# Column sums of w_proj: the weight as the stationary operand, six moving columns, a spread by diagonals

## What was changed

"crow" before: for each of the two rows, 8 blocks of the hidden dimension and 3 parts, one matmul with a single column of `lnv_parts` as the stationary operand and 256 columns of `proj_t` as the moving one, 48 in all; the rows arise on partition 0, VectorE copies them, and "csum" spreads them to all partitions by a matmul with one row of ones.

"crow" after: a 128x128 block of `proj_t` is the stationary operand, and the six columns of `lnv_parts` (3 parts, 2 vectors) move; 2 halves of the output and 8 blocks make 16 matmuls. Output column index now lies on the partitions. VectorE adds the three parts (a reduction to 128x4), and multiplies the identity by each of the four columns, which gives four 128x128 diagonal matrices in `mean_term`, a buffer that is first used for its own purpose later. "csum" multiplies a 128x128 matrix of ones by the diagonals, 256 columns twice, which sums over the partitions and leaves each row on all of them. The places of "crow", "csum" and VectorE's steps in their lists stay.

```diff
-        crow = sb("crow", [1, 2 * D], fp32)
+        ccol = sb("ccol", [P, KD, 2], fp32)
...
             def copy_row():
                 dve.wait_ge(*at(0, crow_done, 1))
-                v.tensor_copy(crow[:], slot[0, "crow", 0][0:1, :]).then_inc(*sig(crow_copied))
+                link_pre(v.tensor_reduce(ccol[:], slot[0, "crow", 0][:, 0:6 * KD].rearrange("p (h a c) -> p h c a", h=KD, c=2),
+                                         AX.X, ALU.add))
+
+                for c in range(2):
+                    for h in range(KD):
+                        last = v.tensor_scalar(mean_term[:, c, h * P:(h + 1) * P], ident[:], ccol[:, h, c:c + 1], None, ALU.mult)
+                last.then_inc(*sig(crow_copied))
...
                     pe.wait_ge(ln_split_ready, 1)
                     pe.wait_ge(ternary_ready[1], 1)
-                    for c in range(2):
-                        i = 0
+                    for h in range(KD):
                         for k in range(NH):
-                            for part in range(3):
-                                last = mm(ps[0:1, c * D:(c + 1) * D], lnv_parts[:, part, c, k:k + 1], proj_t[:, k],
-                                          start=(i == 0), stop=(i == 3 * NH - 1))
-                                i += 1
+                            last = mm(ps[:, h * 6:(h + 1) * 6], proj_t[:, k, h * P:(h + 1) * P],
+                                      lnv_parts[:, :, :, k], start=(k == 0), stop=(k == NH - 1))
                     last.then_inc(*sig(crow_done))
                 elif kind == "csum":
                     pe.wait_ge(*at(b, crow_copied, 1))
-                    mm(ps[:], ones[0:1, :], crow[:], start=True, stop=True).then_inc(*sig(csum_done))
+                    for c in range(2):
+                        last = mm(ps[:, c * D:(c + 1) * D], ones[:], mean_term[:, c], start=True, stop=True)
+                    last.then_inc(*sig(csum_done))
```

## The computation

```python
def absmean(W):                                  # ternary weight: -1, 0 or 1
    gamma = mean(abs(W)) + 1e-6
    Ws = W / gamma
    return sign(Ws) * minimum(round(abs(Ws)), 1.0)

xn = layernorm_without_weights(x)                # x: (8, 512, 256)
q, k, v = heads(xn @ Wq), heads(xn @ Wk), heads(xn @ Wv)     # 16 heads of 16
attn = softmax_over_the_last_64_keys(q @ k.T / 4) @ v
h = gelu(xn @ absmean(W_fc).T)                   # (8, 512, 1024)
h = (h - mean(h)) * rsqrt(var(h) + 1e-5) * ln_w + ln_b
out = x + attn @ Wo + h @ absmean(W_proj).T
```

## The kernel as it stood

| | |
|---|---|
| median of 3 runs | 398.92 us (398.86 to 400.45) |
| the profiled execution | 397.85 us, span 396.0 us |
| mean granted TensorE clock | 0.996 |
| TensorE busy | 373.7 us, 94% of the span |
| VectorE busy | 321.2 us, 81% |
| ScalarE busy | 287.6 us, 73% |
| GpSimd busy | 231.4 us, 58% |
| TensorE in the chain that ended last | 85% |

### One profiled run, no edit

The page is one execution under the profiler, slowest core; times in us unless marked ns, Lnnn a source line. Parts: engine busy times, 40 slices in busy tenths (PEclk is TensorE's granted clock), DMA queues, the critical chain, the costliest instruction groups (busy, mean ns, idle before and its releaser), DMA issues.

```text
span 396.0 us, 13503 instructions
## 1 busy us (share of the span) xinstructions
PE 373.7 (94%) x5820; PEld 268.1 (68%) x5820; DVE 321.2 (81%) x645; ACT 287.6 (73%) x329; POOL 231.4 (58%) x186
## 2 busy tenths in 40 slices
PE   0698898999999999999999999999999999999995
PEld 0346565776577776876677775876677775778873
DVE  3898878699869998699959898599968898998555
ACT  2764249887986698767986698777977598768871
POOL 7901023866586548655576548655576647769871
PEclk9999989999999999999999999999999999999999
DMA  7459009600940267021910258021930256002002
GB/s 272 153 78 123 2 10 181 87 19 5 165 51 18 48 125 134 2 65 33 198 30 18 48 116 142 4 63 33 190 38 17 52 97 109 2 17 66 30 29 82
DMA packets 30685, 29.22 MB, mean 74 GB/s; under 512 B 5665, under 2 KB 29281, under 8 KB 30625
## 3 DMA queue, kind: packets, MB, share of 16 engines
q1 hardware_dynamic: 30624, 28.35, 36.6%
HBM read 7.35 MB, written 4.19 MB: 29 GB/s over the span
## 4 chain that ended last, share of the span: by engine, by line
PE 85%; DMA 4%; DVE 4%; ACT 3%; SPq 2%; issue 1%; POOL 1%; POOLq 1%; ACTq 0%
PE small L1600 15%; PE big L1539 13%; PE big L1513 11%; PE small L1611 10%; PE big L1590 7%; PE big L1578 5%; PE big L1553 5%; PE big L1525 5%; PE small L1627 5%; PE big L1583 4%; PE big L1559 4%; DMA mask_k<-mask_k 2%; SPq L374 2%; DMA gel<-in_w_fc 2%; PE small L1617 2%; PE big L1501 2%
## 5 line engine op out<-in xcount | busy, mean ns | idle before, releaser
L578 POOL TENSOR_TENSOR p_parts<-probs,p_parts 128x1024 f16<-128x1024 f32 x64 | 136.2, 2132 | 112.8 <-ACT p_parts L762 112.8
L761 ACT ACTIVATE probs<-big,exp_scale 128x1024 f32<-128x1024 f32 x64 | 71.4, 1116 | 22.9 <-PE big L1583 20.7
L1016 DVE TENSOR_REDUCE negmax<-big 128x8 f32<-128x1024 f32 x64 | 77.6, 1222 | 7.1 <-PE big L1559 5.7
L762 ACT ACTIVATE p_parts<-big,exp_scale 128x1024 f16<-128x1024 f32 x64 | 71.3, 1115 | 0.0
L1600 PE MATMUL small<-proj_t,g_hi 128*128 128x256 f16 x256 | 57.7, 273 | 0.0
L1600 PE MATMUL small<-proj_t,g_lo 128*128 128x256 f16 x256 | 57.5, 273 | 0.0
L776 ACT ACTIVATE g_hi<-big,lnw_s 128x512 f16<-128x512 f32 x64 | 39.8, 690 | 17.2 <-PE big L1590 17.2
L1539 PE MATMUL big<-fc_t,xt_hi 128*128 128x512 f16 x128 | 48.5, 379 | 1.0 <-DVE g_lo L1010 1.0
L1539 PE MATMUL big<-fc_t,xt_lo 128*128 128x512 f16 x128 | 48.6, 379 | 0.0
L1010 DVE SCALAR_TENSOR_TENSOR g_lo<-big,lnw_s,g_hi 128x512 f16<-128x512 f32 x64 | 46.5, 746 | 2.2 <-ACT g_hi L776 1.8
L749 ACT ACTIVATE gel<-big 128x1024 f32<-128x1024 f32 x32 | 32.7, 1025 | 12.6 <-PE big L1539 12.2
(11 more groups left out here) (130 smaller groups left out, 812.2 us busy)
## 6 DMA issues: line engine op xcount, KB each, us to landing
q_stack<-qk_split SPq DMA_DIRECT2D x48, 128.0 KB, 4.0
k_stack<-qk_split SPq DMA_DIRECT2D x48, 128.0 KB, 5.3
x_in<-in_x SPq DMA_DIRECT2D x8, 512.0 KB, 5.5
out<-y_bufs SPq DMA_DIRECT2D x32, 128.0 KB, 2.4
v_odd<-v_even SPq DMA_DIRECT2D x16, 132.0 KB, 2.5
v_odd<-v_even SPq DMA_DIRECT2D x16, 99.0 KB, 2.2
gel<-in_w_fc SPq DMA_DIRECT2D x1, 1024.0 KB, 6.7
y_bufs<-in_w_proj SPq DMA_DIRECT2D x1, 1024.0 KB, 8.8
```

The lines of the kernel that those rows point to most:

```text
L578: g.tensor_tensor(p_lo[:, (b * NJ + j) % PB], probs[:, (b * NJ + j) % PB], p_hi[:, (b * NJ + j) % PB], ALU.subtract).then_inc(*sig(p_lo_re ...
L761: s.activation(probs[:, (b * NJ + j) % PB].rearrange("p i (u q) -> p u i q", u=2), st, ACT.Exp, scale=exp_scale[:, 0:1]).then_inc(*sig(exp ...
L762: s.activation(p_hi[:, (b * NJ + j) % PB].rearrange("p i (u q) -> p u i q", u=2), st, ACT.Exp, scale=exp_scale[:, 0:1]).then_inc(*sig(p_hi ...
L1016: v.tensor_reduce(negmax[:, :, j], slot[b, "sa", j][:].rearrange("p a (u k) -> p (a u) k", k=P), AX.X, ALU.max, negate=True).then_inc(*sig ...
```

## Measured

Slower: a run takes 0.66% more time than it did.

The changed kernel takes 400.47 us (median of 20 runs, 398.67 to 403.31) beside 397.83 us for the kernel before (median of 20 runs, 396.09 to 400.45). The ratio is 1.0066, with a 95% interval of 1.0048 to 1.0083: slower by about 2.6 us. The profiled execution of the changed kernel took 403.31 us, span 401.5 us, the longest of its 20 runs, so its span alone overstates the loss.

A forecast was written before the change was run, and what follows sets the result against it. It took a transfer, the copy of mask_k, as the bound, not TensorE. Direct effects summed to about zero; up to 2.8 us clock loss less about 1.5 us returned was counted as net 1.4 us, giving 400.3 us, between 398.3 and 402.6.

The forecast's parts named there:

- a net loss of 1.4 us: Around the first scores: up to 2.8 us lost to a slow clock, about 1.5 us returned later, carried to the end.
- same: Outcome that the kernel's time does not change measurably; chance 0.55.
- slower: Outcome that the changed kernel takes measurably longer; chance 0.39.
- The direct gain is worth nothing: First batch's prologue: 3.6 us freed on TensorE lies ahead of the mask_k wait, so 0 us reaches the end.
- VectorE's steps and the broadcast are hidden: Before the first scores: VectorE's about 1 us fits unused time; the broadcast's about 0.2 us extra is mostly hidden.
- The clock falls in the idle time: TensorE, nearly idle from about 34.5 to 39.96 us, falls to 1.2 GHz by 40 us; up to 2.8 us more.
- the early fall: Clock drop by 40 us, slowing eight fc matmuls and two score blocks by up to 2.8 us.
- the later low stretch: Mean clock of 0.62 in 48:52 before the change; full speed there would return about 1.5 us.
- The transfers stay as they are: First batch's prologue: mask_k copy, issued at 31.73 and taking 8.09 us, does not wait for column sums; no transfer cost counted.

The follow-up runs named there:

- the idle time alone: Changed kernel plus an unused tensor of 2016 bytes behind ccol, so later buffers keep their old addresses and TensorE's idle time stays: 399.86 us, ratio 1.0037.
- the addresses alone: Changed kernel at its new addresses, with all 48 old matmuls put ahead of the 16 new ones, their sums unread: 399.16 us, ratio 1.0041.
- The four combinations: TensorE busy, old addresses: 1 (before), 0.9981; busy, new addresses: 1.0037, 1.0041; idle, old addresses: 1.0037, 1.0087; idle, new addresses: 1.0066 (the change).

## Afterwards

### Why the forecast time was met and half of the cause was missed

The forecast was 400.3 us, between 398.3 and 402.6, and the changed kernel took 400.47 us. It was made from a kernel before at 398.92 us, with a net loss of 1.4 us; over 20 runs the kernel before took 397.83 us, and the loss was 2.6 us, 0.66%. From 397.83 us the same sum gives 399.2 us. So the time was met in part by luck: the base was 1.1 us too high, and 1.2 us of the loss came from what the forecast did not have. It held "same" for likelier (0.55) than "slower" (0.39); the measured loss is small, but its interval, 0.48 to 0.83%, is clear of zero.

**The main cause of the outcome.** The loss has two causes, and both act mainly at one place, TensorE's wait for the copy of mask_k ahead of the first scores. TensorE now stands idle for 7.5 us there and its clock falls to half; and the diff moved most buffers to addresses at which the transfers take longer, so that the copy lands later. With all buffers put back to their old addresses the changed kernel lost 0.37% (0.14 to 0.60); that is TensorE's clock after the new idle time. With no instruction changed, only the buffers moved to the addresses of the changed kernel, the kernel before lost 0.37% (0.13 to 0.61); that is the slower transfers, with what the longer wait does to the clock. With both undone and the rest of the change kept, the ratio was 0.9981 (0.9956 to 1.0006). Each is worth about half, but this is rough: counted from the kernel with both undone, the idle time alone makes 0.56% (to 1.0037) and the addresses alone 0.60% (to 1.0041); added as the second, they make 0.25 and 0.29%. Some of these differences go across sets of runs, and they have no interval of their own.

**Where the time is lost.** From the q and k matmuls of the third batch to TensorE's last matmul, the kernel before and the changed kernel (start us, us) take

```profile
90.91 0.39 PE L1513 MATMUL big<-xt_hi,w_hi 128*128 128x512 f16 x1
...
392.97 0.27 PE L1627 MATMUL small<-w_hi,ct_lo 128*128 128x256 f16 x1
```

```profile
96.44 0.39 PE L1519 MATMUL big<-xt_hi,w_hi 128*128 128x512 f16 x1
...
398.52 0.27 PE L1633 MATMUL small<-w_hi,ct_lo 128*128 128x256 f16 x1
```

302.06 and 302.08 us, and the other five profiles lie in the same range. So in these profiles the slower transfers cost nothing in the later batches. Ahead of that, the profile of the changed kernel is 0.9 us longer from the issue of the mask copy to the first scores, 1.4 us from there to the second half of the q and k stage of the second batch, and 0.9 us behind that, where TensorE waits 1.0 us for a copy of k_stack; no other profile has this last wait.

**The direct gain is worth nothing: right.** The forecast said that the time saved on TensorE lies ahead of a wait for the copy of mask_k. It does: the column sums went from 5.40 to 0.57 us, and in the profiled executions the wait behind them went from 1.89 to 7.50 us. The freed time was put at 3.6 us, with the pace of the old matmuls as a bound; it is 4.8 us, since 16 matmuls with six moving columns take 36 ns each and not 112 ns. It changes nothing, as all of it becomes waiting.

**VectorE's steps and the broadcast are hidden: right.** About 1 us was forecast for VectorE and 1.02 us was measured, done by 40.5 us with the first scores at 43.2. The broadcast takes 1.13 us and took 1.12 us, so the 0.2 us that the forecast gave to another weight load or two did not appear.

**The clock falls in the idle time: right, in mechanism and size.** TensorE did nothing from about 35.7 to 43.2 us, the granted clock went from 1.00 to 0.50 between 38 and 39 us, and the eight fc matmuls took 3.53 us where they took 1.83 us. TensorE worked without a gap from 43.2 us on, and the clock was back at 1.00 by 49 us. The Trainium skill, in "TensorE: Matmul & The Clock Gate", Part 1, says that "the default state is throttled, and activity releases the throttle". The trace agrees: the level after the idle time is 0.50, and it rises while TensorE works.

The forecast put the early fall at up to 2.8 us lost and the later low stretch, which would then be absent, at 1.5 us returned; that makes 1.3 us, where it wrote 1.4. Measured in the two profiles, the first scores and the fc matmuls took 5.4 beside 2.8 us (43.19 to 48.57 after, 39.96 to 42.80 before), 2.5 us lost; from there to the second half of the q and k stage it was 11.9 beside 13.0 us (to 60.42 and 55.78), 1.1 us returned; net 1.4 us. Against a kernel whose clock does not fall at all the price is higher: putting back the 48 old matmuls as mere work, at the old addresses, took the time from 399.86 to 397.13 us, 2.7 us, and the profile of that kernel has no low stretch, early or late. How long the clock stays low also shows from run to run: among the 20 runs of the changed kernel, the five with a mean clock of 0.991 took 399.3 us (median) and the fifteen with 0.985 to 0.987 took 400.9 us.

**The transfers stay as they are: wrong; this is the step that failed.** The forecast took the copy of mask_k as a fixed time that nothing of the change touches, and no term of the sum stood for transfers. The diff replaces a buffer of 2048 bytes per partition by one of 32, and buffers are laid out in the order of their declaration, so everything behind it moved by 2016 bytes, the buffers of the stacks from multiples of 512 to 32 beyond. In the four profiles at the old addresses the DMA queue took 35.2 to 37.1% of 16 engines' span for 28.35 MB in 30624 packets, in the three at the new ones 38.8 to 40.0% for the same packets. The copy of mask_k took 7.43 to 8.31 us at the old and 8.95 to 8.99 us at the new addresses. The Trainium skill, in "DMA: Bandwidth & Descriptors", section "How a descriptor splits into AXI transactions", says that a read which does not begin at a multiple of 256 bytes begins at the multiple below, and that the bytes ahead of it are fetched and cost beats of the transfer though they are unused. By that rule, an estimate for one 1024-byte piece of the stacks, read from 32 bytes beyond a multiple, is 5 transactions in place of 4. The trace agrees in direction, with a DMA share of 38.8 to 40.0% beside the 36.6% of the kernel before; the transactions themselves are not seen in it, so this reason is argued and not shown.

**The two causes meet in one wait.** A later copy of the masks also makes TensorE's wait longer. With the buffers moved and nothing else changed, the wait was 2.86 us and not 1.89 us, and in that profile the clock fell behind it and the fc matmuls took 3.26 us. About 0.9 us of the 0.37% (1.5 us) is the later copy itself, by this profile. Runs of equal mean clock put the cost of the moved buffers at 0.8 to 2.1 us, so the clock is not all of it; how the rest divides is not settled.

What stays open: with the kernel before and only a third of its column-sum matmuls, at the old addresses, the loss was 0.87% (0.57 to 1.16), more than the 0.37% (0.14 to 0.60) of the changed kernel at the old addresses. The profile of the former has a second low stretch from about 53 to 56 us, and its stretch from the first scores to the second half of the q and k stage is 18.7 us, beside 17.2 us in the latter; why the clock falls a second time there was not tried. Nor was it tried which of the moved buffers slows the transfers.

### What to carry to other kernels

Time taken from an engine that next waits for a transfer is worth nothing, and on TensorE it can cost: look at what the engine does behind the freed stretch, and whether the clock will be low there. When a diff changes the size of a buffer, look at the addresses of all buffers behind it; here 2016 bytes of padding brought the loss from 0.66 to 0.37%. Two small causes of like size look like one in a single ratio. The four combinations show that there are two; they separate the sizes only as far as one cause does not act through the other, as the later copy does here through the clock.

### What the runs showed of the hardware that was not expected

The 16 weight loads and matmuls of the new column sums are listed so in the changed kernel (ns, min/median/max, then first and last start in us):

```profile
L1653 PEld LDWEIGHTS small<-lnv_parts,proj_t x16: 95/96/98, 35.0 to 35.5; 128*128 128x128 f16 x16
L1653 PE MATMUL small<-lnv_parts,proj_t x16: 171/172/173, 35.1 to 35.5; 128*128 128x6 bf16 x16
```

Each 128x128 fp16 load is listed with 96 ns and each matmul with 172 ns, but all 16 pairs took 0.57 us, 36 ns a pair; their listed times overlap. With 256 moving columns and a single stationary column a pair took 112 ns.

With most buffers moved down by 2016 bytes, those of the stacks from multiples of 512 to 32 bytes beyond, the same 30624 packets cost 38.8 to 40.0% of the DMA engines' span and not 35.2 to 37.1%.
